# A recommender tower in FP32: picked tables on 128 partitions, weight loads limited to four ahead

## What was changed

- The picked tables are padded to 1024 rows on the host and lie on 128 partitions, not 125; so do the one-hot tiles and the picked ids.
- The tables are issued after weight pairs 5 and 7 (before: 3 and 5). From the fifth on, the load of a pair waits until the pair four before it is split by ScalarE. The ids of the first tile are loaded by themselves.
- In the first tile the splits stand behind a chunk's work, not ahead of it; the two tables are split at chunks 2 and 3 (before: 1 and 2); the picks run in chunks 2 to 5 (before: 1 to 4) and are taken after chunk 6. In later tiles a chunk's one-hots are made after its split.
- The 32x32 transpose writes the products of a sample in their final order; ScalarE's `compact_products` is gone, and `h1` shares the place of `prod`.
- For the seventh chunk VectorE copies the raw half first, and ScalarE follows it. For the last tile, chunk 5 is multiplied after two bursts of products and chunk 6 after all four.

```diff
-TABLE_AFTER = [3, 5]
+TABLE_AFTER = [5, 7]
+W_AHEAD = 4
-def weights_in(q):
-    return range(4) if q == 0 else range(2 * q + 2, min(2 * q + 4, W_PAIRS))
+def weights_after(q):
+    return range(2 * q + 2, min(2 * q + 4, W_PAIRS))
 def hots_in(tile, q):
     if tile.t == 0:
-        return [(0, g) for g in (2 * q - 2, 2 * q - 1) if 0 <= g < HOTS]
+        return [(0, g) for g in (2 * q - 4, 2 * q - 3)] if 2 <= q < NQ - 1 else []
-def picks_taken_at(tile):
-    return 5 if tile.t == 0 else 3
+def picks_taken_after(tile, q):
+    return tile.parity == 0 and q == (NQ - 1 if tile.t == 0 else 2)
...
-        prod32 = sb("prod32", [P, FEATURES, BLOCK32])
-        h1 = prod32[:, :H1 // BLOCK32, :].rearrange("p g s -> p (g s)")
-        prod = sb("prod", [P, FEATURES * FEATURES])
+        prod = sb("prod", [P, BLOCK32 * FEATURES])
+        h1 = prod[:, :H1]
...
             def load_weights(j):
+                if j >= W_AHEAD:
+                    sp.wait_ge(w_hi_ready, j - W_AHEAD + 1)
                 sp.dma_start(w_raw[:, 2 * j:2 * j + 2, :], weights[j].rearrange("p (k n) -> p k n", k=2)
                              ).then_inc(w_loaded[j], 16)
             def load_table(k):
                 load_pick_ids(0, k)
-                sp.dma_start(table_raw[k][:, :, :], picked_tables[k].rearrange("(p b) d -> p b d", b=ROW_BLOCKS)
+                sp.dma_start(table_raw[k][:, :, :], picked_tables[k].rearrange("p (b d) -> p b d", b=ROW_BLOCKS)
                              ).then_inc(table_loaded[k], 16)
-            sp.dma_start(ids_sb[:, :], ids[:, :]).then_inc(ids_loaded, 16)
+            sp.dma_start(ids_sb[:, :GATHERS], ids[:, :GATHERS]).then_inc(first_ids_loaded, 16)
+            sp.dma_start(ids_sb[:, GATHERS:], ids[:, GATHERS:]).then_inc(ids_loaded, 16)
...
             def step(tile, prev, n):                  # ScalarE
-                before = {1: compact_products, 2: extras_hi, 3: relu1, 4: h1_hi}
+                before = {2: extras_hi, 3: relu1, 4: h1_hi}
+                if n == 0:
+                    split_weights(0)
+                    split_weights(1)
                 for q in range(NQ):
-                    if n == 0:
-                        for j in weights_in(q):
-                            split_weights(j)
-                        if 1 <= q <= len(PICKED):
-                            split_table(q - 1)
                     if prev is not None and q in before:
                         before[q](prev, n)
-                    if tile is not None and tile.parity == 0 and q == picks_taken_at(tile):
-                        pick_halves_hi(tile.pair)
                     if tile is not None:
                         embedding_hi(tile, q, n)
+                        if picks_taken_after(tile, q):
+                            pick_halves_hi(tile.pair)
+                    if n == 0:
+                        for j in weights_after(q):
+                            split_weights(j)
+                        if q in (2, 3):
+                            split_table(q - 2)
...
-                nc.vector.transpose(prod32[:, :, :],
-                                    gram[:, :, 0:FEATURES].rearrange("p s g -> p g s")).then_inc(prod32_ready, 1)
+                nc.vector.transpose(prod[:, :].rearrange("p (f g) -> p f g", g=FEATURES),
+                                    gram[:, :, 0:FEATURES].rearrange("p s g -> p g s")).then_inc(prod_ready, 1)
...
                 if tile is None:                      # TensorE, behind the last tile
                     products(prev, n, 0)
                     products(prev, n, 1)
-                    multiply_rows(prev, NQ - 1, n - 1)
+                    multiply_rows(prev, NQ - 2, n - 1)
                     products(prev, n, 2)
                     products(prev, n, 3)
+                    multiply_rows(prev, NQ - 1, n - 1)
                     multiply_picks(prev, n)
```

More of the change, by code:

```diff
@@ L32 @@
 NQ = len(CHUNKS)
-ROWS = 1000
 ROW_BLOCKS = 8
-K_ROWS = ROWS // ROW_BLOCKS
 HOT_BLOCKS = 2
@@ L148, in build @@
         emb_lo = [sb(f"emb_lo{b}", [P, CHUNK * P], F32R) for b in range(2)]
-        table_hi = [sb(f"table_hi{k}", [K_ROWS, ROW_BLOCKS, DIM], F32R) for k in range(len(PICKED))]
+        table_hi = [sb(f"table_hi{k}", [P, ROW_BLOCKS, DIM], F32R) for k in range(len(PICKED))]
         table_raw, table_lo = [], []
@@ L154, in build @@
             sb(f"table_area{k}", [P, ROW_BLOCKS * DIM + align // 4])
[L155 to L159, removed]
+            table_raw.append(nc.alloc_sbuf_tensor_at(f"table_raw{k}", [P, ROW_BLOCKS, DIM], F32, offset=at))
+            table_lo.append(nc.alloc_sbuf_tensor_at(f"table_lo{k}", [P, ROW_BLOCKS, DIM], F32R, offset=at))
+        row_number = sb("row_number", [P, ROW_BLOCKS])
+        pick_ids_sb = [sb(f"pick_ids_sb{k}", [P, PAIR], I32) for k in range(len(PICKED))]
+        hot = [sb(f"hot{b}", [P, HOT_BLOCKS, PAIR], F32R) for b in range(2)]
         pick_hi = sb("pick_hi", [P, len(PICKED) * PAIR], F32R)
         pick_lo = sb("pick_lo", [P, len(PICKED) * PAIR], F32R)
-        prod32 = sb("prod32", [P, FEATURES, BLOCK32])
-        h1 = prod32[:, :H1 // BLOCK32, :].rearrange("p g s -> p (g s)")
-        prod = sb("prod", [P, FEATURES * FEATURES])
+        prod = sb("prod", [P, BLOCK32 * FEATURES])
+        h1 = prod[:, :H1]
         extra = sb("extra", [P, EXTRAS])
@@ L176, in build @@
         misc = pb("misc")
-        picks = pb("picks")
+        picks = pb("picks")[:, :len(PICKED) * PAIR]
         gram_banks = gram[:, :, :].rearrange("p (b s) g -> p b (s g)", b=2)
@@ L183, in build @@
         small_loaded = sem("small_loaded")
+        first_ids_loaded = sem("first_ids_loaded")
         ids_loaded = sem("ids_loaded")
@@ L212, in build @@
         gram_ready = sem("gram_ready")
-        prod32_ready = sem("prod32_ready")
         prod_ready = sem("prod_ready")
@@ L235, in load_pick_ids @@
                     sp.wait_ge(hot_ready, ((pair - 1) * HOTS + (k + 1) * TABLE_HOTS) * HOT_BLOCKS)
-                sp.dma_start(pick_ids_sb[k][:, :], pick_ids[pair, k].partition_broadcast(K_ROWS)
+                sp.dma_start(pick_ids_sb[k][:, :], pick_ids[pair, k].partition_broadcast(P)
                              ).then_inc(pick_ids_loaded[k], 16)
             def load_weights(j):
+                if j >= W_AHEAD:
+                    sp.wait_ge(w_hi_ready, j - W_AHEAD + 1)
                 sp.dma_start(w_raw[:, 2 * j:2 * j + 2, :], weights[j].rearrange("p (k n) -> p k n", k=2)
@@ L279, in step @@
                 if n == 0:
+                    pool.wait_ge(first_ids_loaded, 16)
+                elif n == 1:
                     pool.wait_ge(ids_loaded, 16)
@@ L315, in pick_halves_hi @@
                     act.wait_ge(pick_multiplied, 2 * pair)
-                nc.scalar.copy(pick_hi[:, :], picks[:, :]).then_inc(pick_hi_ready, 1)
+                nc.scalar.copy(pick_hi[:, :], picks).then_inc(pick_hi_ready, 1)
             def embedding_hi(tile, q, n):
@@ L320, in embedding_hi @@
                 b = tile.bank(q)
-                act.wait_ge(transposed, tile.chunks(q))
+                if q < NQ - 1:
+                    act.wait_ge(transposed, tile.chunks(q))
+                else:
+                    act.wait_ge(raw_ready, tile.chunks(q))
                 if n >= 1 or q >= 2:
@@ L325, in embedding_hi @@
                 nc.scalar.copy(emb_hi[b][:, :width], trans[b][:, :width]).then_inc(hi_ready, 1)
[L327 to L334, removed]
             def extras_hi(prev, n):
@@ L410, in pick_halves_lo @@
                 dve.wait_ge(pick_hi_ready, pair + 1)
-                nc.vector.tensor_tensor(pick_lo[:, :], picks[:, :], pick_hi[:, :].bitcast(F32),
+                nc.vector.tensor_tensor(pick_lo[:, :], picks, pick_hi[:, :].bitcast(F32),
                                         ALU.subtract).then_inc(pick_lo_ready, 1)
@@ L419, in pick_raw @@
                     embT[:, :, GATHERS:FEATURES],
-                    picks[:, :].rearrange("d (f h s) -> d h s f", f=len(PICKED), h=2)[:, tile.parity, :, :]
+                    picks.rearrange("d (f h s) -> d h s f", f=len(PICKED), h=2)[:, tile.parity, :, :]
                 ).then_inc(pick_raw_ready, 1)
@@ L425, in embedding_raw @@
                 b = tile.bank(q)
-                dve.wait_ge(hi_ready, tile.chunks(q))
+                if q < NQ - 1:
+                    dve.wait_ge(hi_ready, tile.chunks(q))
+                else:
+                    dve.wait_ge(transposed, tile.chunks(q))
                 if q == 0 and n >= 1:
@@ L447, in products_by_sample @@
                 if n >= 2:
-                    dve.wait_ge(prod_ready, prev.t)
-                nc.vector.transpose(prod32[:, :, :],
-                                    gram[:, :, 0:FEATURES].rearrange("p s g -> p g s")).then_inc(prod32_ready, 1)
+                    dve.wait_ge(extra_ready, prev.t * 3)
+                    dve.wait_ge(h1_transposed, prev.t)
+                nc.vector.transpose(prod[:, :].rearrange("p (f g) -> p g f", g=FEATURES),
```

(36 more changed lines are left out.)

## The program it belongs to

```python
e = jnp.stack([tbl_f[ids[:, f]] for f in range(27)], axis=1)   # 2048 x 27 x 128
inter = jnp.einsum('bfd,bgd->bfg', e, e)[:, triu_i, triu_j]     # 351 products a sample
z = jnp.concatenate([e.reshape(2048, -1), inter, dense_ctx], axis=1)   # 3823 wide
h = jnp.maximum(z @ W_top1 + b_top1, 0.0)    # 512 wide
h = jnp.maximum(h @ W_top2 + b_top2, 0.0)    # 256 wide
y = h @ W_top3
```

## The kernel as it stood

| what | value |
|---|---|
| measured, median of 3 | 571.52 us |
| the profiled execution | 571.3 us, span 569.5 us |
| TensorE busy | 523.1 us (92%) |
| GpSimd, VectorE, ScalarE busy | 381.1, 255.0, 133.8 us |
| chain that ended last | PE 84%, DMA 5%, DVE 4%, ACT 3% |

### One profiled run, no edit

The page is one execution under the profiler, slowest core; times in us unless marked ns, Lnnn a source line. Parts: engine busy times, 40 slices in busy tenths (PEclk is TensorE's granted clock), DMA queues, the critical chain, the costliest instruction groups (busy, mean ns, idle before and its releaser), DMA issues.

```text
span 569.5 us, 14822 instructions
## 1 busy us (share of the span) xinstructions
PE 523.1 (92%) x6496; PEld 427.6 (75%) x6496; DVE 255.0 (45%) x557; ACT 133.8 (23%) x235; POOL 381.1 (67%) x407
## 2 busy tenths in 40 slices
PE   0548699999999999999999999999999999999995
PEld 0336578787888878787888878787787878887884
DVE  3447554442534454352634454352634444252532
ACT  6466321120202221120212221121212221030211
POOL 5777547677776777677776777677677777677000
PEclk9978799999999999999999999999999999999998
DMA  8983212122222222122212222122222221122000
GB/s 263 261 287 109 53 29 61 48 65 53 61 57 57 52 56 63 48 61 57 62 52 57 52 58 61 48 64 55 56 53 62 56 54 53 50 54 52 12 1 2
DMA packets 18227, 39.24 MB, mean 69 GB/s; under 512 B 6954, under 2 KB 9466, under 8 KB 18164
## 3 DMA queue, kind: packets, MB, share of 16 engines
q0 software_dynamic: 12800, 26.24, 17.9%
q1 hardware_dynamic: 5364, 12.07, 6.8%
HBM read 38.27 MB, written 0.01 MB: 67 GB/s over the span
## 4 chain that ended last, share of the span: by engine, by line
PE 84%; DMA 5%; DVE 4%; ACT 3%; issue 2%; SPq 1%; DVEq 0%; ACTq 0%
PE acc L547 21%; PE acc L551 19%; PE acc L548 19%; PE gram L614 7%; PE trans L543 7%; DMA w_raw<-weights 5%; PE picks L566 3%; PE picks L567 2%; DVE emb_lo L441 2%; PE misc L547 1%; PE misc L551 1%; PE misc L548 1%; PE misc L652 1%; ACT emb_hi L325 1%; PE misc L630 1%
## 5 line engine op out<-in xcount | busy, mean ns | idle before, releaser
L288 POOL DMA_INDIRECT rows<-table,ids_sb x400 | 380.3, 951 | 145.6 <-issue 114.2
L547 PE MATMUL acc<-w_hi,emb_hi 128*128 128x512 f32 x400 | 172.2, 431 | 17.3 <-DVE emb_lo L441 17.1
L548 PE MATMUL acc<-w_lo,emb_hi 128*128 128x512 f32 x400 | 161.9, 405 | 0.0
L551 PE MATMUL acc<-w_hi,emb_lo 128*128 128x512 f32 x400 | 161.8, 405 | 0.0
L441 DVE TENSOR_TENSOR emb_lo<-trans,emb_hi 128x512 fp32r<-128x512 f32 (+1 forms) x112 | 70.2, 627 | 164.9 <-ACT emb_hi L325 164.9
L325 ACT CAST emb_hi<-trans 128x512 fp32r<-128x512 f32 (+1 forms) x112 | 60.6, 541 | 232.4 <-PE trans L543 232.4
L547 PEld LDWEIGHTS acc<-w_hi,emb_hi 128*128 128x128 f32 x400 | 77.6, 194 | 35.3 <-issue 21.0
L551 PEld LDWEIGHTS acc<-w_hi,emb_lo 128*128 128x128 f32 x400 | 77.8, 194 | 18.9
L548 PEld LDWEIGHTS acc<-w_lo,emb_hi 128*128 128x128 f32 x400 | 78.2, 195 | 13.9
L543 PE MATMUL trans<-ident,rows 128*128 128x128 f32 x400 | 64.6, 280 | 18.5 <-DMA rows<-table,ids_sb 18.5
L432 DVE COPY embT<-trans 128x512 f32<-128x512 f32 (+1 forms) x112 | 69.6, 622 | 0.0
(11 more groups left out here) (55 smaller groups left out, 402.9 us busy)
## 6 DMA issues: line engine op xcount, KB each, us to landing
w_raw<-weights SPq DMA_DIRECT2D x16, 512.0 KB, 20.5
rows<-table,ids_sb POOLq DMA_INDIRECT x400, 2.5
pick_ids_sb<-pick_ids SPq DMA_DIRECT2D x16, 125.0 KB
table_raw<-table SPq DMA_DIRECT2D x2, 500.0 KB
ids_sb<-ids SPq DMA_DIRECT2D x1, 200.0 KB, 2.6
b_sb<-b SPq DMA_DIRECT2D x1, 128.0 KB, 10.7
w_sb<-w SPq DMA_DIRECT2D x1, 128.0 KB, 15.1
dense_sb<-dense SPq DMA_DIRECT2D x1, 128.0 KB, 14.5
```

Of the source, the lines that this page charges most:

```text
L288: nc.gpsimd.indirect_dma_start(rows[:, f, :], None, tables[f], bass.IndirectOffsetOnAxis(ap=ids_sb[:, tile.t * GATHERS + f:tile.t * GATHER ...
L547: nc.tensor.matmul(into, hi, weight_hi, start=first, stop=False)
L548: nc.tensor.matmul(into, hi, weight_lo, start=False, stop=False)
L551: return nc.tensor.matmul(into, lo, weight_hi, start=False, stop=final)
```

## Measured

About level: a run takes 0.33% less time than it did.

The changed kernel takes 569.3 us (median of 7, 568.21 to 570.17); the kernel before, on the same chip, 571.2 us. The ratio is 0.9967, with a 95% interval of 0.9953 to 0.998: 1.9 us faster (0.3%), and outside the predicted range of 550.5 to 562 us.

What follows compares the result with a forecast made beforehand. It took weight and table loading over the DMA to bound the start and TensorE the rest. Minus 16.5 us at the start, minus 0.3 at the tail and about 1 back for stalls: 571.5 - 15.8 = 555.7 us, range 550.5 to 562.

Steps and rivals of the forecast that it cites:

- The step that failed: After the first tile: TensorE is busy 15.00 of 15 us, so reordering on VectorE or ScalarE should not show; no time counted.
- The cause at the start: First tile's weight loads: pairs queued behind two 125-partition tables land late, the seventh at 34.09 us; 128 partitions should restore order.
- It is the order in which weights land that counts, more than the rate: At the start: ScalarE waits for the fifth and seventh weight pairs although the DMA moves about 290 GB/s; no separate size.
- The start: Up to the first products: about 8.9 MB at 290 GB/s, picks near 43 us, products near 51 not 68: minus 16.5 us.
- The 1 us put down for stalls in the first tile: In the first tile: about 1 us of the gain goes back for stalls.
- The tail: End of the kernel: ScalarE's compaction (0.81 us) goes, but TensorE's deferred work fills that gap: minus 0.3 us.
- The rival named: At the start: load, split and chunk waits idle the DMA; products near 71 us, 574.5 us total; chance of slower 0.06.

## Afterwards

### Why the prediction was wrong

The main cause of the measured outcome: the start of the kernel gained 12.4 us, and 9.8 us of it was given back over 14 steps (0.70 us each) of the part that runs on TensorE, because the changed 32x32 transpose writes its output at a stride and takes 1.94 us in place of 1.07. With nothing but that stride taken out (for the time alone, as the products then lie in another order), the changed kernel took 556.2 us, beside 570.65 us for the kernel before, and those steps 451.6 us in place of 461.7. With the strided transpose alone put into the kernel before, that one took 577.0 us.

- **The step that failed: "After that the kernel is TensorE-bound (15.00 of 15 us), so reordering on VectorE or ScalarE should not show there."** From this the part after the first tile was put at nothing in the sum, and it measured +9.8 us. The new order itself did not show: with the stride taken out, the steps took 451.6 us, where the kernel before has 451.9. What showed was a longer operation on VectorE. A full TensorE says that the others keep up, not by how much. The slack was near nothing: in the step of the kernel before that the trace shows, VectorE's one-hots of chunk 0 start at 144.22 us and TensorE's picks on them at 144.95 us. In VectorE's queue the transpose stands ahead of those one-hots; 0.86 us more there became a wait of up to 0.7 us for TensorE, 13 times from 75 to 530 us, 6.3 us in all where it had been 0.4. With those one-hots made ahead of the transpose, which stayed slow, the steps were 8.1 us shorter.
- **The transpose was not priced at all.** The prediction counted only the compaction on ScalarE that goes away. In the diff that it was made on, the output view stands as `p f g`, a running row; it is `p g f`, 27 elements apart. The input, shape and element count are as before, so only the strides tell: at 108 bytes from element to element it took 1937 ns, in a running row 1074, for 864 elements a partition. The Trainium skill, "SBUF — State Buffer", section "Door 1: The DMA port swizzle", says that an access which leaves a 16-byte line pays a penalty, so that a stride of four FP32 values is as far as one gets for free. With that the traces agree in direction.
- **The cause at the start was right: the tables on 125 partitions hold up the weights behind them.** With only their layout (and that of their ids and one-hots) changed to 128, the kernel before went from 570.87 to 557.7 us and its first products from 68 to 54 us; with 125 partitions put back, those of the changed kernel went from 55.6 to 64 us. The layout makes up the whole gain at the start. How it does so was only argued: that the tables load a few DMA engines unevenly, no run here shows. The Trainium skill, "DMA: Bandwidth & Descriptors", section "Why a DMA increments its semaphore by 16 and not by 1", states that a DMA is dealt to the largest number of engines, up to 16, that divides the slowest dimension of both its source and its destination. Worked out from that page, as an estimate, 125 partitions get 5 engines and 128 get 16. The traces agree in effect (212 GB/s with 125 partitions against 297 from 14 to 28 us in the changed kernel); how many engines a load used, no run here shows.
- **"It is the order in which weights land that counts, more than the rate" was not settled.** With all loads issued at once, the layout moved both: the seventh pair of weight blocks landed at 21.0 us in place of 34.1, and the rate from 14 to 28 us rose from 261 to 389 GB/s. The limit of four loads, to which the prediction gave a part, shows none: with it taken out of the changed kernel, the first products began at 55.2 us, against 55.6, though the rate in that stretch rose from 297 to 390 GB/s.
- **The start was over-sized: 16.5 us forecast (its own 51 us in place of 68 would make 17), 12.4 measured.** The sum took the DMA as the limit. The eleventh pair of weight blocks did land at 32.0 us, as forecast (31 to 34), but the first tile's picks were taken at 48.35 us and not at 43: from 28 to 42 us VectorE and ScalarE, which split the weights, worked 13.30 and 13.43 of 14 us. From the picks to the first products it took 7.2 us, for 8 forecast. The 1 us put down for stalls in the first tile falls into the same stretch; no run tells it apart.
- **The tail, forecast at -0.3 us, came to +0.3 us** (with the last tile's step). With the strided transpose alone in the kernel before, ScalarE's compaction, 0.81 us of the chain there, goes, but the transpose in that chain grows from 1.09 to 1.94 us; this part was 1.1 us shorter in that run, and its last 12 matmuls alone took 1.68 us at a granted clock of 1.00, in place of 2.93 at 0.59. So no gain of the missing compaction is shown. In the full change's trace the last products wait 1.1 us for the raw copy of the last chunk, since the matmuls of chunk 5 no longer stand in front of them.
- **The rival named did not come about: that each weight load waits for ScalarE's split, ScalarE for TensorE, and this loop leaves the DMA idle.** With the limit of four the loads moved 297 GB/s in place of 390 without it, but behind the first pair ScalarE waited for none of them.

The measured sum is -12.4 + 9.8 + 0.3 = -2.3 us of span, where the prediction had -15.8.

### What to carry to other kernels

A busy bottleneck engine proves no slack on the engines that feed it: before calling their work free, look at how long its operands were ready ahead of use, and follow their queue back from there. When an operation is given a new output view, price it by its strides, even if shape and count are the same; a pass that it saves on an idle engine may be worth less than the stride costs on a queue that feeds the bottleneck. Tables loaded on 125 partitions held up the loads queued behind them here; try the layout alone before adding limits and reorderings: here it gained 13.2 us by itself.

### What the runs showed of the hardware

- A 32x32 block transpose of 128x864 FP32 from PSUM took 1074 ns with running output and 1937 ns at a stride of 27 elements, within 6 ns in every kernel here.
- Two 500 KB loads on 125 partitions, with their ids, among the weights took a third off the rate of all loads (261 against 389 GB/s from 14 to 28 us, all issued at once, layout alone changed).
- Picks with 128 partitions in place of 125 took the same time (median 283 and 281 ns for one matmul).
